# One-row SyncE transfers in place of 45 GpSimd gathers in a three-layer graph network kernel

**Profile.** How to read it: one execution, slowest core, us unless ns; L and a number is a source line. 1 busy time by engine, 2 the same in 40 slices (tenths; PEclk the granted TensorE clock), 3 DMA queues, 4 the chain that set the end, 5 groups by cost and what they waited for, 6 DMA issues and landing times.

```text
span 6812.9 us, 133017 instructions
## 1 busy us (share of the span) xinstructions
PE 5081.2 (75%) x24591; PEld 4770.6 (70%) x24591; DVE 4110.6 (60%) x11908; ACT 4639.4 (68%) x10625; POOL 4934.2 (72%) x5211
## 2 busy tenths in 40 slices
PE   7988888888887898888888888755555556555557
PEld 6988888888886788888887888744554545455455
DVE  4655555555556465555555555665666666666667
ACT  4877777777776687777777777674555555555558
POOL 6777777777775777777777777557777777777772
PEclk6555555555555655555555555567788888888889
DMA  7333333333332433333333333265556665665564
GB/s 208 94 87 87 91 89 86 90 90 88 86 91 53 129 91 89 90 88 87 91 90 87 87 92 89 63 187 160 170 163 166 180 169 163 171 178 167 162 184 137
DMA packets 719455, 812.61 MB, mean 119 GB/s; under 512 B 170824, under 2 KB 532626, under 8 KB 718466
## 3 DMA queue, kind: packets, MB, share of 16 engines
q1 hardware_dynamic: 558482, 468.06, 23.6%
q0 software_dynamic: 159968, 334.75, 21.3%
q10 hardware_dynamic: 144, 0.14, 0.0%
HBM read 753.61 MB, written 48.89 MB: 118 GB/s over the span
## 4 chain that ended last, share of the span: by engine, by line
PE 22%; POOL 14%; issue 10%; DVE 10%; DMA 6%; DVEq 2%; ACT 1%; SPq 1%; POOLq 0%; ACTq 0%
POOL G L737 14%; PE bA L848 8%; PE bS L883 7%; DVE acc L1503 4%; DMA st<-d_neg 3%; PE bE L883 2%; DVE bA L1738 2%; PE bM L883 2%; DMA G<-ztable,idx 2%; DMA G<-table,idx 2%; DVE ch L1744 1%; PE bA L758 1%; DVEq L1503 1%; DVE G L1570 1%; DVEq L1360 1%
## 5 line engine op out<-in xcount | busy, mean ns | idle before, releaser
L737 POOL DMA_INDIRECT G<-table,idx x3322 | 3139.0, 945 | 1031.3 <-issue 914.5
L883 PE MATMUL bS<-G,S 128*128 x8816 | 2031.9, 390 | 363.0 <-DVE acc L1503 222.2
L883 PEld LDWEIGHTS bS<-G,S 128*128 128x128 f32 x8816 | 1750.1, 280 | 481.3 <-issue 473.3
L737 POOL DMA_INDIRECT G<-ztable,idx x1661 | 1567.2, 944 | 522.2 <-issue 471.5
L1145 ACT ACTIVATE S<-iota_row,nd 128x128 f32<-128x128 f32 x5904 | 1864.3, 387 | 82.0 <-issue 33.8
L848 PEld LDWEIGHTS bA<-adst,st 128*128 128x128 f32 x7872 | 1796.5, 333 | 117.5 <-issue 113.9
L848 PE MATMUL bA<-adst,st 128*128 x7872 | 1696.3, 340 | 83.7 <-issue 73.4
L1503 DVE TENSOR_TENSOR acc<-acc,bS 128x136 f32 (+1 forms) x4408 | 1279.4, 290 | 569.8 <-DVE acc L1503 91.4
L1149 ACT ACTIVATE S<-S,one_col 128x512 f32<-128x512 f32 x1476 | 1065.3, 722 | 47.9
L1124 ACT ACTIVATE st<-xd,neg_p 128x512 f32<-128x512 bf16 x972 | 689.6, 709 | 526.0 <-PE bA L848 500.9
L758 PE MATMUL bA<-ident,G 128*128 128x128 f32 x1664 | 329.0, 339 | 686.2 <-DVE ch L1744 574.4
(11 more groups left out here) (220 smaller groups left out, 3648.6 us busy)
## 6 DMA issues: line engine op xcount, KB each, us to landing
xd<-d_drel SPq DMA_DIRECT2D x328, 384.0 KB, 4.5
xd<-in_ew SPq DMA_DIRECT2D x312, 256.0 KB
st<-d_neg SPq DMA_DIRECT2D x312, 256.0 KB
G<-table,idx POOLq DMA_INDIRECT x3322
isend<-in_ew SPq DMA_DIRECT2D x104, 256.0 KB
isend<-d_neg SPq DMA_DIRECT2D x104, 256.0 KB
G<-ztable,idx POOLq DMA_INDIRECT x1661
table<-G SPq DMA_DIRECT2D x48, 264.0 KB, 4.3
```

Source lines behind the costliest of these rows:

```text
L737: pool.indirect_dma_start(G[:, r, c, 0:width], None, from_table, bass.IndirectOffsetOnAxis(ap=idx[:, r, c:c + 1], axis=0)).then_inc(gather ...
L883: mm = pe.matmul(bank_of(l, u, r, k)[:, j * w:(j + 1) * w], S[:, onehots(r, i), s, :], Gf[:, bass.ds(chunk_at[0][s], w)], start=True, stop ...
```

**Starting point.**

| what | before |
|---|---|
| time, median of three runs | 6815.23 us (6813.4 to 6815.98) |
| profiled execution: time, span | 6814.9 us, 6812.9 us |
| TensorE, its weight loads, VectorE, ScalarE, GpSimd busy | 75%, 70%, 60%, 68%, 72% of the span |
| gathers of the attention layers | 3322, first start at 57.2 us, last at 4378.6 us |
| gathers of the last layer | 1661, first start at 4592.4 us, last at 6664.6 us |
| GpSimd idle before its work on `G`, by what ended it | issue 1390.6 us in 4562 gaps; TensorE 94.5 us in 300 gaps |

**Task.**

```python
h = (x @ W).reshape(N, HEADS, HEAD_DIM)
e = leaky_relu(a_src[src] + a_dst[dst])
ex = exp(e - segment_max(e, dst)[dst])
out = segment_sum(h[src] * (ex / denom[dst])[:, :, None], dst) + bias      # layers 1 and 2
...
msgs = z[dst] @ Wd + z[src] @ Ws + edge_weight[:, None] * ww + bm
agg = segment_max(msgs, dst)                                               # last layer
out = layernorm(x + relu(z @ W1a + agg @ W1b + b1) @ W2 + b2)
```

**Change tried.** In iterations 1 to 9 of the five-batch loop, the batches in ring slots 3 and 1 of both attention layers (18 in each), and those in slot 3 of the last layer (nine), have their last chunk fetched by SyncE. It loads the 128 indices into one partition, reads them into registers 16 at a time, and starts one transfer of one row for each, into a tile `wide` of its own. These transfers are spread over the bodies of the batches before, up to 55 rows a body in an attention layer and 32 in the last, a quarter (an eighth) of them behind each group of the loads that were there. GpSimd gathers 31 chunks in such a batch. In an attention layer VectorE copies the tile to its place in `G` ahead of `logits`; in the last layer TensorE reads the tile directly. The counts that others wait for are reduced accordingly.

```diff
+WIDE_C = CB - 1
+WIDE_R = (3, 1)
+WIDE_N = 9
...
+        wide = sb("wide", [P, 2, TW])
+        regs_wide = sb("regs_wide", [1, 2, P], I32)
...
+        def wide_at(l, b, r, it):
+            return r in WIDE_R[:2 if l < 2 else 1] and (not isinstance(b, int) or 1 <= it <= WIDE_N)
...
+            def wide_load(l, b, r, it):
+                k = WIDE_R.index(r)
+                sp.dma_start(regs_wide[0:1, k, :], d_wide[bass.ds(b, 1), :]).then_inc(wide_idx, 16)
+
+            def wide_rows(l, r, it, lo, hi):
+                k = WIDE_R.index(r)
+                to, width = (table[l], TW) if l < 2 else (ztable, HID)
+                sem_in, _ = wide_landed(l, r, it)
+                if lo == 0:
+                    n = 2 * (it - 1) + (1 if r == WIDE_R[1] else 2) if l < 2 else it
+                    sp.wait_ge(wide_idx, x_groups(6) + 16 * (l * 2 * WIDE_N + n))
+                    sp.nop(nofuse=True)
+                    if n_free(l, r, it) is not None:
+                        sp.wait_ge(*n_free(l, r, it))
+                        sp.nop(nofuse=True)
+                for p in range(lo, hi, 16):
+                    n = min(16, hi - p)
+                    for j, at in enumerate(registers(regs_wide[0:1, k, p:p + n])):
+                        sp.dma_start(wide[p + j:p + j + 1, k, 0:width], to[bass.ds(at, 1), :]).then_inc(sem_in, 16)
...
+            def wide_part(l, b, r, it, j, parts):
+                a, c = WIDE_R
+                late, soon = it, it + 1
+                if l == 2:
+                    steps = {4: ((a, soon, 0, 32),), 0: ((a, late, 32, 64),), 1: ((a, late, 64, 96),), 2: ((a, late, 96, P),), 3: ()}[r]
+                else:
+                    steps = {0: ((a, late, 0, 55),), 1: ((a, late, 55, 110),), 2: ((a, late, 110, P), (c, soon, 0, 37)),
+                             3: ((c, soon, 37, 92),), 4: ((c, soon, 92, P),)}[r]
+                for w, at, lo, hi in steps:
...
+                    first, last = lo + (hi - lo) * j // parts, lo + (hi - lo) * (j + 1) // parts
+                    if last > first:
+                        wide_rows(l, w, at, first, last)
...
                 def body(b, r, it):
                     if not isinstance(b, int) or b + 4 < UNITS:
                         drel_load(l, b + 4, 1)
                         drel_load(l, b + 4, 2)
+                    wide_part(l, b, r, it, 0, 4)
                     if not isinstance(b, int) or b + RING < UNITS:
                         exp_load(l, b + RING, r, it + 1)
                     sel_load(l, b + 2, (r + 2) % RING, it + (r + 2) // RING)
+                    wide_part(l, b, r, it, 1, 4)
                     if not isinstance(b, int) or b + 2 < NB:
                         mask_load(l, b + 2, (r + 2) % RING, it + (r + 2) // RING)
+                    wide_part(l, b, r, it, 2, 4)
                     if not isinstance(b, int) or b + RING < NB:
                         idx_load(l, b + RING, r, it + 1)
                     if not isinstance(b, int) or b + RING < UNITS:
                         drel_load(l, b + RING, 0)
+                    wide_part(l, b, r, it, 3, 4)
...
                     for st_ in range(NS):
                         step_load(b, st_)
+                        wide_part(l, b, r, it, st_, NS)
...
-                    for c in range(chunks_of(b)):
+                    for c in range(WIDE_C if wide_at(l, b, r, it) else chunks_of(b)):
...
+                    if s == NS - 1 and wide_at(l, b, r, it):
+                        pe.wait_ge(*wide_landed(l, r, it))
+                        pe.nop(nofuse=True)
                     for j in range(SC):
-                        tr = turn(Y_bank[s % 2][:, j * P:(j + 1) * P], G[:, r, s * SC + j, 0:HID])
+                        from_wide = s * SC + j == WIDE_C and wide_at(l, b, r, it)
+                        frm = wide[:, WIDE_R.index(r), 0:HID] if from_wide else G[:, r, s * SC + j, 0:HID]
+                        tr = turn(Y_bank[s % 2][:, j * P:(j + 1) * P], frm)
...
                 def logits(b, r, it):
+                    if wide_at(l, b, r, it):
+                        dve.wait_ge(*wide_landed(l, r, it))
+                        dve.nop(nofuse=True)
+                        n_wide = x_groups(7) + l * 2 * WIDE_N + 2 * (it - 1) + (1 if r == WIDE_R[1] else 2)
+                        vec.tensor_copy(G[:, r, WIDE_C, 0:TW], wide[:, WIDE_R.index(r), :]).then_inc(wide_used, 1)
+                        dve.wait_ge(wide_used, n_wide)
+                        dve.nop(nofuse=True)
                     dve.wait_ge(gathered[r], rows_landed(l, b, r, it))
```

More of the change, by code:

```diff
@@ L62 @@
 EPS = 1.0e-5
+assert all(0 < r < RING and RING * WIDE_N + r < LAST_B for r in WIDE_R)
 assert KB * P == NCH and KB <= KQ and HEADS * CB == P and NH * 2 == NT
@@ L112, in columns, with gnn_program @@
     return slice(at, at + widths[name])
-def gnn_program(nc, x, xt, dst_rows, dst_ends, dst_last, d_idx, d_ew, first, rest, out):
+def gnn_program(nc, x, xt, dst_rows, dst_ends, dst_last, d_idx, d_wide, d_ew, first, rest, out):
     with ExitStack() as ctx:
@@ L277, in gnn_program @@
         zt_got, zh_ps, zh_step, zh_out = sem("zt_got"), sem("zh_ps"), sem("zh_step"), sem("zh_out")
-        xin_in = sems("xin_in", XR)
+        block_in = sems("block_in", XR)
+        xin_in, wide_in, wide_idx, wide_used = block_in, block_in[0:6], block_in[6], block_in[7]
         own_in, x_turned, xt_made, y_made, ht_made, pooled = sems("own_in", 3), sem("x_turned"), sem("xt_made"), sem("y_made"), sem("ht_made"), sem("pooled")
@@ L304, in chunks_of, with x_groups, wide_sofar, wide_landed @@
             return LAST_C if isinstance(b, int) and b == LAST_B else CB
+        def x_groups(k):
+            return 16 * (NG // XR + (1 if k < NG % XR else 0))
+        def wide_at(l, b, r, it):
+            return r in WIDE_R[:2 if l < 2 else 1] and (not isinstance(b, int) or 1 <= it <= WIDE_N)
+        def wide_sofar(l, r, it):
+            if r not in WIDE_R:
+                return 0
+            return l * WIDE_N + (max(0, min(it, WIDE_N)) if isinstance(it, int) else it)
+        def wide_landed(l, r, it):
+            k = 2 * l + WIDE_R.index(r)
+            return wide_in[k], x_groups(k) + 16 * P * it
         def rows_landed(l, b, r, it):
             short = 16 * (CB - LAST_C)
-            return 512 * landed(l, r, it) - short * ((l if r == LAST_B % RING else 0) + (1 if chunks_of(b) < CB else 0))
+            ends = (l if r == LAST_B % RING else 0) + (1 if chunks_of(b) < CB else 0)
+            if r in WIDE_R and not isinstance(it, int):
+                return 496 * landed(0, r, it) + 16 + l * (512 * B_OF[r] - 16 * WIDE_N) - short * l * (r == LAST_B % RING)
+            return 512 * landed(l, r, it) - short * ends - 16 * wide_sofar(l, r, it)
+        def piece_landed(b, r, it, m):
+            if m == 3 and r == WIDE_R[0] and not isinstance(it, int):
+                return 112 * landed(0, r, it) + 16
+            short = CB - chunks_of(b) + (wide_sofar(0, r, it) if r == WIDE_R[0] else 0) if m == 3 else 0
+            return 128 * (it + 1) - 16 * short
         def unit_landed(l, r, it):
@@ L386, in table_store, with registers @@
                 sp.dma_start(table_rows(to, g), HT[:, g % 4, 0:n, 0:w]).then_inc(stored[g % 4], 16)
+            def registers(v):
+                _, values = nc.values_load_multi_w_load_instructions(
+                    v, engines=[ENG.SP], min_val=0, max_val=N_NODES - 1, bass_reorder=False,
+                    skip_runtime_bounds_check_because="the source of an edge is a node")
+                return values
+            def wide_load(l, b, r, it):
+                k = WIDE_R.index(r)
+                sp.dma_start(regs_wide[0:1, k, :], d_wide[bass.ds(b, 1), :]).then_inc(wide_idx, 16)
@@ new lines, in n_free @@
+            def n_free(l, r, it):
+                if l < 2:
+                    n = l * 2 * WIDE_N + 2 * (it - 1) + (1 if r == WIDE_R[1] else 2) - 2
+                    return (wide_used, x_groups(7) + n) if due(n) else None
+                if isinstance(it, int) and it == 1:
+                    return (wide_used, x_groups(7) + 4 * WIDE_N)
+                return (v_turned, NS * (RING * (it - 1) + r + 1))
+            def wide_part(l, b, r, it, j, parts):
[7 more added lines that the diff above has]
+                for w, at, lo, hi in steps:
+                    if isinstance(at, int) and not 1 <= at <= WIDE_N:
+                        continue
+                    first, last = lo + (hi - lo) * j // parts, lo + (hi - lo) * (j + 1) // parts
+                    if last > first:
+                        wide_rows(l, w, at, first, last)
+                if j == parts - 1 and r in ((1, 4) if l < 2 else (3,)):
+                    w, at = (c, soon) if r == 1 else (a, soon)
+                    if not isinstance(at, int) or 1 <= at <= WIDE_N:
+                        wide_load(l, RING * at + w, w, at)
@@ L391, in idx_load @@
                     for m in range(4):
```

(8 more changed lines are left out.)

**Forecast.** The prediction took GpSimd's gathers to bound all three layers: 45 left out at 1.24 us take 56 us off 6815, giving 6759 us, and with a few late loads 6765 us; range 6752 to 7150 us.

**Effect.** The edit saved 0.83% of the run time.

The kernel takes 6759.11 us (median of four runs, 6758.11 to 6761.77), against 6815.6 us for the kernel before in the same comparison. The ratio is 0.9917, with a 95% interval of 0.9905 to 0.9929: 56 us faster.

A forecast was written before the change was run, and what follows sets the result against it.

The forecast's parts named there:

- The gathers bound the kernel: All three layers: GpSimd's gathers, 0.94 us plus a 0.30 us gap, set the pace; each one left out saves 1.24 us.
- The sum: All three layers: 18 + 18 + 9 = 45 gathers left out at 1.24 us, 56 us off 6815, giving 6759 us.
- late loads: SyncE's queue: a few loads come late, which puts the forecast at 6765 us instead of 6759 us.
- SyncE keeps up: Attention layers: SyncE fits 256 rows per five batches, at 0.53 to 0.6 us a row against about 0.66 us of room.
- the open term: SyncE's queue: whether it can issue the added rows beside its other loads, about 30 us per five batches.
- The way to the other side: Attention layers: rows cost about 0.75 us, SyncE needs 222 us per five batches, about 7200 us; slower by over 0.2%: 0.38.

**Why the prediction was right.**

The kernel became 56 us faster because GpSimd gathers 45 chunks less, and GpSimd's gathers, one each 1.248 us, set the pace of all three edge stages. With the gathers left out and no transfers in their place it took 6758.94 us, and with the transfers in place 6759.11 us. The forecast was right in its mechanism and its sum; that SyncE kept up was a close thing, and there the forecast had some luck.

- **The gathers bound the kernel.** The prediction read this from GpSimd's unbroken row of 0.94 us and 0.30 us and from VectorE's idle time before each batch. The three stages became shorter by 22.9, 22.2 and 10.9 us, where 18, 18 and nine gathers were left out; at 1.248 us each those are 22.5, 22.5 and 11.2 us. The Trainium skill, on the page "DMA: Bandwidth & Descriptors", section "SWDGE vs HWDGE vs iDMA", says that for transfers issued on GpSimd software there computes the descriptors, and that for SyncE's hardware does. No run here shows how either does it; what the trace shows is 0.94 us of GpSimd for a gather of 128 rows and 0.228 us of SyncE for the issue of one row.
- **The sum.** It was 45 x 1.24 = 56 us and 6759 us. The measured time is 6759.11 us. The forecast of 6765 us added a few microseconds for late loads; they came, with 76 us of ScalarE's waits for `xd` in the first attention layer, but fell into idle time. With the one-row transfers added and every gather kept, the kernel took 6815.68 us, as before.
- **SyncE keeps up.** This was the open term: for the 256 rows of five batches the prediction counted 0.66 us a row as the room, and foresaw a price of 0.53 to 0.6 us. The other loads took SyncE (1700 - 1437.7) / 1700 = 15% of the kernel before, 31 us for five batches, as was estimated with 30 us. A row costs about (196 - 31) / 256 = 0.64 us. So it fits, but by a hair: 196 of 197 us, and SyncE shows no wait at all from 400 to 1400 us. That margin of about 1 us was not in the forecast's reach, and this is where it was lucky. The parts were mis-sized in opposite ways. The issue was cheaper than any row of before showed, 0.42 us from one to the next where 0.53 and 0.67 us had been read off other loads; the register read was dearer, 48.8 us a pass or 0.19 us a row, and the prediction had put under 0.1 us on it, without a row that shows one.
- **The way to the other side.** The prediction gave about 7200 us for rows of 0.75 us, from SyncE becoming the bound; its own range ended at 7150 us, short of that. The change does not reach it, but the mechanism is real and was near: with a quarter more issues, which makes SyncE's pass 217 us long, the kernel took 7058 us.

For the register read the Trainium skill has a figure of its own, on the page "Runtime: NRT & Kernel Launch", section "Instruction fetch mechanics": about 200 ns a register. The page speaks of loads from HBM; here the registers are read from an on-chip tile. One kind of read agrees with it, 14 registers in 3.06 us or 0.22 us each; another is at half of it, 14 registers in 1.38 us or 0.10 us each.

**What to carry to other kernels.**

Where one engine issues without a break and the others wait for its work, what is taken off it was worth its full pace here, 56 us for 45 gathers, and a queue that mostly waits on semaphores can take the work over for nothing. Count the room of that queue before filling it: its time per pass less its waits, and for each small transfer the step from one issue to the next plus the read of its registers, not the duration of the issue alone. The room ends sharply: 256 rows a pass cost nothing here, 320 cost 299 us. A queue whose waits are gone has no room left, even when the time has not moved: here it was full at 196 of 197 us.

**What the runs showed of the hardware that had not been expected.**

A transfer of one row with a register address is issued in 0.228 us, less than the 0.33 to 0.38 us of most of SyncE's other loads (`idx`, `xd`, `st`, `nd`), and far less than the 0.58 us of a small two-row load into one partition. Why the two-row load is dearer was not tried. Some 5760 transfers of 512 or 528 bytes, beside some 90 GB/s of traffic in the attention layers and 170 GB/s in the last, left the gathers' pace as it was, at 1.248 and 1.249 us.

The time of a register read, 0.92 to 3.18 us in the first attention layer, goes by the number of registers and by the index at which the read starts. These are two reads of 14 registers after the change, the first from index 50, the second from index 64 (from the starts in the code and the order of the reads):

```profile
L425 SPq TENSOR_LOAD <-regs_wide x1: 3060/3060/3060, 1815.6 to 1815.6; - x1
```

```profile
L425 SPq TENSOR_LOAD <-regs_wide x1: 1375/1375/1375, 1826.0 to 1826.0; - x1
```

In the attention layers every read that starts at a multiple of four (0, 64, 68, 92, 96) is short: nine registers in 0.92 to 1.00 us, 13 in 1.15 to 1.18, 14 in 1.37 to 1.42. Every read that starts elsewhere is long: nine in 2.05 to 2.19 us, 13 in 2.86 to 2.90, 14 in 3.05 to 3.18. In the last layer all reads are of four registers from a multiple of four, 0.50 us at the median; four from index 110 or 119 take 1.05 to 1.08 us. No run moved the starts alone, so the cause is read off and not tried. If it is the start, reads from multiples of four throughout would cost some 256 x 0.10 = 26 us a pass instead of 48.8 us, an estimate from these numbers: the room that the queue lacks here.
